# A CIN and MLP kernel on one core: transposes of x, the second half of P and the spread of x change their places in the step

## The chip, the cores and the metric

The kernel runs on one core of one Trainium2 chip. The metric is the device time of one execution in microseconds (us). TensorE multiplies, VectorE (DVE), ScalarE (ACT) and GpSimd (POOL) do the rest, and GpSimd's queue issues the gathers from the tables.

## What is computed

39 embedding tables are looked up for a batch of 1024 rows, 16 numbers for each field. Two CIN layers follow, then three dense layers:

```python
e = jnp.stack([tbl_0[ids[:, 0]], ..., tbl_38[ids[:, 38]]], axis=1)   # 1024 x 39 x 16
for W in (W0, W1):                                                  # 39*39 x 128, 39*128 x 128
    z = jnp.einsum('bmd,bnd->bdmn', X0, Xi).reshape(B, D, M0 * mi)
    Xi = jnp.einsum('bdp,po->bod', z, W)
z = jnp.sum(concatenate(both Xi), axis=-1)                          # 1024 x 256
h = maximum(concatenate([z, dense_ctx]) @ W_top1 + b_top1, 0)
h = maximum(h @ W_top2 + b_top2, 0)
y = h @ W_top3
```

Since the second layer is only wanted summed over d, the kernel first forms P, the product of x (fields by d) with the first layer's output x1 (outputs by d), summed over d for each batch row, and then multiplies P with W1.

## The kernel before

The batch is cut in 32 steps of 32 rows, so that a step has 512 columns (32 rows x 16 d). Four steps make a group. The engines' programs are written out by hand: what stands in a loop body is the order of an engine's queue, and semaphores tie the queues together. The code numbers the steps s.

**Gathers and parts.** GpSimd issues ten indirect DMAs a step (L324) into one of three buffers. ScalarE and VectorE split the fp32 values in three bf16 parts: part_high (L533), part_rest (L666), part_mid (L538), part_low (L671). turn_parts (L678) turns them on VectorE into x3, with fields on the rows. All of this is done for step s + 1 inside step s.

**Picks.** TensorE's pick_first (L333, 128 rows) multiplies x3 with a 0/1 matrix, and ScalarE copies the result into first (copy_first, L545). The seven picks (L338) write the other factor of the products into one of four PSUM banks. Picks 0, 1, 3, 4, 5 and 6 use 64 rows each, one of a pair the upper and one the lower half of the array; pick 2 uses 128. VectorE multiplies each with first (multiply_fields, L692).

**First layer.** Chunks 0, 1, 3 and 4 are split in a high part (round_high, ScalarE, L559) and a low part (take_low, VectorE, L704), and take three matmuls (L361 to L363). Chunk 2 is small (L554, L699, one matmul L357), and chunks 5 and 6 go in fp32 (L366). The sum is in x1_ps; copy_x1 (L565) copies it, turn_x1 (L373) transposes it in four blocks, and copy_x1t (L571) copies that.

**P.** turn_x (L382) transposes 40 rows of first in four blocks into a part of the same PSUM banks that P uses. spread_x (L711, VectorE) multiplies it with a 0/1 pattern into xb. multiply_layers(s, half) (L396) does eight matmuls of 64 rows for each half, and copy_prod (L580, ScalarE) copies the result.

**Layer 2 and the top.** P of a group is multiplied with W1 (L412) in the next steps, and the top layers (L430 to L442) of a group come later still. They are fitted into the seven places fill(s, 0) to fill(s, 6): in three of four steps layer 2 in places 0 to 2, in the fourth step a block of the top layers in each place. The first steps have no fills.

TensorE's order in a step is at L468 to L507, ScalarE's at L621 to L648, VectorE's at L745 to L755. In step s before the change TensorE does: fill 0, turn_x1(s - 1), picks 3 and 4, fill 1, first half of P(s - 1), picks 5 and 6, fill 2, layer1 chunk 0, second half of P(s - 1), chunks 1 and 2, turn_x(s), pick_first(s + 1), picks 0 and 1 of s + 1, chunks 3, 4 and 5, pick 2, chunk 6. VectorE's order in a step is: product 0, product 1, low 0, product 2, low 1, product 3, low 2, product 4, low 3, rest, product 5, low 4, part_low, turn_parts, product 6, spread_x(s). The waits that matter around the change:

```python
turn_x(s):             wait first_ready >= s + 1, prod_ready >= 2 * s
multiply_layers(s, 0): wait x1t_ready >= s + 1, xb_ready >= s + 1
multiply_layers(s, 1): wait prod_ready >= 2 * s + 1
spread_x(s):           wait x_turned >= s + 1
pick_first(s):         wait turned >= s + 1
picks 5 and 6 of s:    wait small_low >= s + 1      # take_low of chunk 2
```

Of the kernel before, what the change touches and what calls it, by code (L numbers as in the profile page):

```python
# [24 lines left out]
STEPS = BATCH // STEP  # L25
# [13 lines left out]
SMALL_AT = 2  # L39
# [97 lines left out]
def build(nc, ids, tables, dense, w0a, w0b, w1, wt1, wt1d, wt2, wt3, b1, b2, select_d, own_d, eye_d, out):  # L137
    with ExitStack() as ctx:
# [191 lines left out]
        def _(pe):  # L330
# [5 lines left out]
            def pick(s, c):  # L336
                half = slice(0, 64) if c in UPPER else slice(64, P) if c in LOWER else slice(0, P)
                nc.tensor.matmul(z_bank(c)[:, :], select[half, 1 + c, :], x3[half, s % 2, :],  # L338
                                 start=True, stop=True).then_inc(picked, 1)
# [30 lines left out]
            def turn_x1(s):  # L370
                pe.wait_ge(x1_ready, s + 1)
                for g in range(BLOCKS):
                    last = nc.tensor.transpose(x1_ps[:, g * P:(g + 1) * P], x1[:, s % 2, g * P:(g + 1) * P],  # L373
                                               eye[:, :])
                last.then_inc(x1_turned, 1)

            def turn_x(s):
                pe.wait_ge(first_ready, s + 1)
                if s:
                    pe.wait_ge(prod_ready, 2 * s)  # L380
                for g in range(BLOCKS):
                    last = nc.tensor.transpose(x_ps[:, g * NM:(g + 1) * NM], first[0:NM, s % 2, g * P:(g + 1) * P],  # L382
                                               eye[0:NM, 0:NM])
                last.then_inc(x_turned, 1)

            def multiply_layers(s, half):
                if half == 0:
                    pe.wait_ge(x1t_ready, s + 1)
                    pe.wait_ge(xb_ready, s + 1)
                else:  # L390
                    pe.wait_ge(prod_ready, 2 * s + 1)
                for i in range(2):
                    g = 2 * half + i
                    for q in range(STRIPS):
                        r = slice(64 * q, 64 * q + 64)
                        last = nc.tensor.matmul(prod_ps[:, q, i * OWNERS * NM:(i + 1) * OWNERS * NM],  # L396
                                                x1t[r, s % 2, g, :],
                                                xb[r, s % 2, g, :, :].rearrange("p b m -> p (b m)"),
                                                start=True, stop=True)
                last.then_inc(prod_done, 1)  # L400
# [16 lines left out]
            def top_layers(u, i):  # L417
                cols, batch = top_columns(u)
                bank_ps = top_bank(u, i)
                if i == 0:  # L420
                    pe.wait_ge(weights_loaded, 16 * WEIGHT_LOADS)
                    pe.wait_ge(dense_ready, 2)
                    pe.wait_ge(outs_ready, TOPS[u][0][-1] + 1)
                if TOPS[u][1]:
                    if i:
                        pe.wait_ge(mlp_copied, MLP * u + i)
                else:
                    pe.wait_ge(mlp_copied, MLP * u + i - (i not in (MLP1, MLP - 1)))
                if i < MLP1:
                    nc.tensor.matmul(bank_ps, wtd_r[:, i * P:(i + 1) * P], dense_r[:, batch], start=True, stop=False)  # L430
                    for layer in range(2):
                        at = WT1_AT + layer * H1 + i * P
                        last = nc.tensor.matmul(bank_ps, weights[:, at:at + P], outs[:, layer, cols],  # L433
                                                start=False, stop=layer == 1)
                elif i < MLP1 + MLP2:
                    for j in range(MLP1):
                        at = WT2_AT + j * H2 + (i - MLP1) * P
                        last = nc.tensor.matmul(bank_ps, weights[:, at:at + P], h1[:, j, cols],  # L438
                                                start=j == 0, stop=j == MLP1 - 1)
                else:  # L440
                    for j in range(MLP2):
                        last = nc.tensor.matmul(bank_ps[0:1, :], wt3_sb[:, j:j + 1], h2[:, j, cols],  # L442
                                                start=j == 0, stop=j == MLP2 - 1)
                last.then_inc(mlp_done, 1)

            def fill(s, i):

                if layer2_in(s) is not None and i < len(L2_FIELDS):
                    at = L2_STEP * (s % GROUP - 1) + sum(L2_FIELDS[:i])
                    layer2(layer2_in(s), at, at + L2_FIELDS[i])  # L450
                if top_block(s, i):
                    pe.wait_ge(outs_ready, s // GROUP - 1)
                    top_layers(*top_block(s, i))
# [14 lines left out]
            for s in range(STEPS):  # L468
                fill(s, 0)
                if s:  # L470
                    turn_x1(s - 1)
                pe.wait_ge(first_ready, s + 1)
                wait_free(s, 0)
                pick(s, 3)
                pick(s, 4)
                fill(s, 1)
                if s:
                    multiply_layers(s - 1, 0)
                wait_free(s, 1)
                wait_free(s, 2)  # L480
                pick(s, 5)
                pick(s, 6)
                fill(s, 2)
                layer1(s, 0)
                fill(s, 3)
                if s:
                    multiply_layers(s - 1, 1)
                layer1(s, 1)
                fill(s, 4)
                layer1(s, 2)  # L490
                turn_x(s)
                if s + 1 < STEPS:
                    wait_free(s, 3)
                    pick_first(s + 1)
                    wait_free(s, 4)
                    wait_free(s, 5)
                    pick(s + 1, 0)
                    pick(s + 1, 1)
                fill(s, 5)
                layer1(s, 3)  # L500
                layer1(s, 4)
                fill(s, 6)
                layer1(s, 5)
                if s + 1 < STEPS:
                    wait_free(s, 6)
                    pick(s + 1, 2)
                layer1(s, 6)  # L507
            end = STEPS - 1
            top_layers(6, 0)
            turn_x1(end)  # L510
            top_layers(6, 1)
            multiply_layers(end, 0)
            top_layers(6, 2)
# [12 lines left out]
        def _(act):  # L526
# [13 lines left out]
            def copy_first(s):  # L540
                act.wait_ge(first_picked, s + 1)
                if s >= 2:
                    act.wait_ge(made, CHUNKS * (s - 1))
                    act.wait_ge(x_turned, s - 1)
                nc.scalar.copy(first[:, s % 2, :].rearrange("p (b d) -> p b d", d=D),  # L545
                               z_bank(-1)[:, :].rearrange("p (d b) -> p b d", d=D)).then_inc(first_ready, 1)
# [74 lines left out]
            for s in range(STEPS):  # L621
                end_fill(s, 0)
                round_high(s, 2)
                if s:
                    copy_x1t(s - 1)
                end_fill(s, 1)
                round_high(s, 3)
                if s + 1 < STEPS:
                    part_high(s + 1)
                if s:  # L630
                    copy_prod(s - 1, 0)
                end_fill(s, 2)
                round_high(s, 4)
                end_fill(s, 3)
                if s + 1 < STEPS:
                    part_mid(s + 1)
                if s:
                    copy_prod(s - 1, 1)
                end_fill(s, 4)
                if s + 1 < STEPS:  # L640
                    copy_first(s + 1)
                end_fill(s, 5)
                if s + 1 < STEPS:
                    round_high(s + 1, 0)
                    round_high(s + 1, 1)
                end_fill(s, 6)
                copy_x1(s)
            end = STEPS - 1  # L648
# [14 lines left out]
        def _(dve):  # L663
# [81 lines left out]
            for s in range(STEPS):  # L745
                for c in range(CHUNKS):
                    if c == 5 and s + 1 < STEPS:
                        part_rest(s + 1)
                    if c == 6 and s + 1 < STEPS:
                        part_low(s + 1)  # L750
                        turn_parts(s + 1)
                    multiply_fields(s, c)
                    if c:
                        take_low(s, c - 1)
                spread_x(s)  # L755


# [52 lines left out]
```

## Time and profile before

| | us |
|---|---|
| median of 3 runs | 460.38 |
| lowest and highest | 459.86, 460.52 |
| the profiled execution | 459.01 |
| its span | 457.2 |
| PE busy, PE weight loads busy | 423.2, 287.2 |
| DVE, ACT, POOL busy | 324.5, 231.1, 304.5 |

All times in rows of the trace are from the start of the span, in us. The profiled execution's own time is 1.8 us longer than the span, and all readings of the trace are made against it. In a row of the timeline, instructions of one kind that follow each other are put together ("x8"), the second number is the time from the first one's start to the last one's end, and brackets hold the idle time of the engine before it with what ended it. Matmuls overlap: the distance of two starts tells more than their durations. PEld is TensorE's weight load.

### The profile page before, as it was taken

The page shows a single profiled execution, that of the slowest core. Times are in us where ns is not written, and L with a number is a line of the kernel's source. Part 1 is how long each engine was busy: PE and PEld are TensorE (multiplying, and loading weights), DVE is VectorE, ACT ScalarE, POOL GpSimd, SP SyncE. Part 2 cuts the span into 40 slices and gives each one's busy share as a digit, 9 for nine tenths or more (in the row PEclk, how much of TensorE's full clock was granted, in tenths as well). Part 3 has the DMA queues.
Part 4 walks back from the last instruction along what each step waited for, and adds up shares of the span by engine and source line. Part 5 has one row for each costly group of instructions (what it writes and reads, how often), then busy time and mean ns, then how long its engine had stood idle before and what let it go on. Part 6 is the DMA issues. An engine that isn't in the chain of part 4 may idle for free.

```text
span 457.2 us, 7147 instructions
## 1 busy us (share of the span) xinstructions
PE 423.2 (93%) x2536; PEld 287.2 (63%) x2536; DVE 324.5 (71%) x524; ACT 231.1 (51%) x460; POOL 304.5 (67%) x324
## 2 busy tenths in 40 slices
PE   4358778899999999999999999999999999999997
PEld 1025444566677666766676766666676676766796
DVE  2577878688876888688876888588877878588400
ACT  1325544455565556455565556455564556455423
POOL 5777777777777777777777777777777777730000
PEclk9768999799999999999999999999999999999999
DMA  7221222200000000000000000000000000000000
GB/s 202 64 55 31 55 55 54 53 8 6 8 7 9 8 6 6 8 8 8 8 6 8 8 6 8 7 8 8 7 8 7 8 8 6 6 5 2 0 1 2
DMA packets 17811, 8.92 MB, mean 20 GB/s; under 512 B 6568, under 2 KB 16944, under 8 KB 17776
## 3 DMA queue, kind: packets, MB, share of 16 engines
q0 software_dynamic: 10240, 2.58, 6.5%
q1 hardware_dynamic: 7536, 5.88, 4.7%
q8 instruction: 21, 0.34, 0.3%
q14 instruction: 14, 0.11, 0.1%
HBM read 8.43 MB, written 0.00 MB: 18 GB/s over the span
## 4 chain that ended last, share of the span: by engine, by line
PE 80%; POOL 12%; issue 4%; ACT 1%; DMA 1%; DVE 0%; POOLq 0%
PE l_ps L412 17%; POOL emb L324 12%; PE x_ps L366 11%; PE prod_ps L396 9%; PE x_ps L361 8%; PE z_ps L338 7%; PE x_ps L362 6%; PE x_ps L363 6%; PE x_ps L373 3%; PE l_ps L438 3%; PE prod_ps L382 2%; PE l_ps L433 2%; PE z_ps L333 2%; PE x_ps L357 1%; ACT x L565 1%
## 5 line engine op out<-in xcount | busy, mean ns | idle before, releaser
L324 POOL DMA_INDIRECT emb<-in_tables,rows_at x320 | 304.3, 951 | 99.8 <-issue 97.2
L692 DVE TENSOR_TENSOR z_ps<-z_ps,first 128x512 f32<-128x512 f32 x160 | 108.6, 697 | 69.8 <-PE z_ps L338 61.7
L704 DVE TENSOR_TENSOR low<-z_ps,high 128x512 fp32r<-128x512 f32 x128 | 87.9, 686 | 5.6 <-ACT high L559 2.4
L559 ACT CAST high<-z_ps 128x512 fp32r<-128x512 f32 x128 | 74.5, 587 | 34.3 <-DVE z_ps L692 34.0
L412 PEld LDWEIGHTS l_ps<-prod,w_sb 128*128 128x128 f32 x624 | 76.3, 191 | 22.3 <-issue 22.0
L412 PE MATMUL l_ps<-prod,w_sb 128*128 128x128 f32 x624 | 84.8, 282 | 0.0
L366 PE MATMUL x_ps<-products,ws_a 128*128 128x512 f32 x128 | 65.9, 598 | 0.0
L361 PE MATMUL x_ps<-high,ws_h 128*128 128x512 f32 x128 | 61.8, 483 | 0.0
L580 ACT COPY prod<-prod_ps 128x640 f32<-128x640 f32 x64 | 44.4, 694 | 32.5 <-PE prod_ps L396 32.5
L396 PE MATMUL prod_ps<-xb,x1t 64*128 64x160 f32 x512 | 52.4, 323 | 5.5 <-ACT prod L580 3.9
L338 PE MATMUL z_ps<-x,select 64*128 64x512 bf16 (+1 forms) x224 | 50.7, 393 | 6.2 <-DVE small L699 3.7
L362 PE MATMUL x_ps<-high,ws_l 128*128 128x512 f32 x128 | 52.3, 408 | 0.0
L363 PE MATMUL x_ps<-low,ws_h 128*128 128x512 f32 x128 | 52.3, 408 | 0.0
L396 PEld LDWEIGHTS prod_ps<-xb,x1t 64*128 64x128 f32 x512 | 36.8, 186 | 20.5 <-issue 7.7
L565 ACT COPY x<-x_ps 128x512 f32<-128x512 f32 x32 | 18.8, 587 | 49.5 <-PE x_ps L366 49.5
L692 DVE TENSOR_TENSOR products<-z_ps,first 128x512 f32<-128x512 f32 x64 | 42.6, 666 | 0.0
L545 ACT COPY first<-z_ps 128x512 f32<-128x512 f32 x32 | 18.8, 587 | 36.0 <-PE z_ps L333 36.0
L361 PEld LDWEIGHTS x_ps<-high,ws_h 128*128 128x128 f32 x128 | 24.9, 195 | 14.6 <-issue 10.5
L366 PEld LDWEIGHTS x_ps<-products,ws_a 128*128 128x128 f32 x128 | 24.2, 192 | 15.4 <-issue 12.1
L711 DVE TENSOR_TENSOR xb<-prod_ps,own 128x624 f32<-128x624 f32 x32 | 25.8, 805 | 8.7 <-PE prod_ps L382 7.1
L338 PEld LDWEIGHTS z_ps<-x,select 64*128 64x128 bf16 (+1 forms) x224 | 12.8, 94 | 30.1 <-issue 24.5
L363 PEld LDWEIGHTS x_ps<-low,ws_h 128*128 128x128 f32 x128 | 25.1, 196 | 6.2
(61 smaller groups left out, 393.2 us busy)
## 6 DMA issues: line engine op xcount, KB each, us to landing
emb<-in_tables,rows_at POOLq DMA_INDIRECT x320, 2.3
w_sb<-in_w SPq DMA_DIRECT2D x3, 640.0 KB, 4.8
weights<-in_wt SPq DMA_DIRECT2D x2, 512.0 KB, 3.9
w_sb<-in_w SPq DMA_DIRECT2D x1, 576.0 KB, 4.4
select_f<-in_select SPq DMA_DIRECT2D x1, 512.0 KB, 3.4
ws_a<-in_w0a SPq DMA_DIRECT2D x1, 448.0 KB, 4.5
ws_b<-in_w0b SPq DMA_DIRECT2D x1, 448.0 KB, 6.6
dense_f<-in_dense SPq DMA_DIRECT2D x1, 384.0 KB, 7.1
```

The costliest lines, as they stand in the source:

```text
L324: pool.indirect_dma_start(emb[0:rows, s % EMBS, j, :], None, tables, bass.IndirectOffsetOnAxis(ap=rows_at[0:rows, s, j:j + 1].bitcast(U32) ...
L338: nc.tensor.matmul(z_bank(c)[:, :], select[half, 1 + c, :], x3[half, s % 2, :], start=True, stop=True).then_inc(picked, 1)
L361: nc.tensor.matmul(x1_ps[:, :], ws_h[:, c, :], high[:, i, :], start=start, stop=False)
L362: nc.tensor.matmul(x1_ps[:, :], ws_l[:, c, :], high[:, i, :], start=False, stop=False)
L363: last = nc.tensor.matmul(x1_ps[:, :], ws_h[:, c, :], low[:, i, :], start=False, stop=stop)
L366: last = nc.tensor.matmul(x1_ps[:, :], ws_a[:, c, :], products[:, s % 2, c - FULL_AT, :], start=start, stop=stop)
L396: last = nc.tensor.matmul(prod_ps[:, q, i * OWNERS * NM:(i + 1) * OWNERS * NM], x1t[r, s % 2, g, :], xb[r, s % 2, g, :, :].rearrange("p b ...
L412: last = nc.tensor.matmul(l2_ps[:, 0:GB], w1_sb[:, m, :], prod[:, g % 2, m, :], start=m == 0, stop=m == NF - 1)
L559: nc.scalar.copy(by_batch(high[:, i % len(SPLIT), :]), product(c)).then_inc(split_high, 1)
L580: nc.scalar.copy(prod[:, g % 2, :, b:b + STEP // 2].rearrange("p m (q b) -> p m q b", q=STRIPS), prod_ps[:, :, 0:2 * OWNERS * NM].rearrang ...
L692: nc.vector.tensor_tensor(to, product(c), by_batch(first[:, s % 2, :]), ALU.mult).then_inc(made, 1)
L704: nc.vector.tensor_tensor(by_batch(low[:, i % len(SPLIT), :]), product(c), by_batch(high[:, i % len(SPLIT), :]), ALU.subtract).then_inc(sp ...
```

## The change

Three pieces move; no instruction is added or taken away. (1) TensorE: turn_x(s) no longer stands behind layer1 chunk 2 of step s, but behind turn_x1(s) in step s + 1, directly ahead of picks 3 and 4. (2) TensorE: the second half of P(s - 1) moves from behind layer1 chunk 0 to behind picks 0 and 1 of step s + 1. On ScalarE its copy moves with it, behind copy_first and round_high for chunk 0. (3) VectorE: spread_x(s) moves from the end of step s to step s + 1, behind the low part of chunk 1 and ahead of product 3.

```diff
@@ tensor
                 fill(s, 0)
                 if s:
                     turn_x1(s - 1)
+                    turn_x(s - 1)
                 pe.wait_ge(first_ready, s + 1)
                 wait_free(s, 0)
                 pick(s, 3)
@@
                 layer1(s, 0)
                 fill(s, 3)
-                if s:
-                    multiply_layers(s - 1, 1)
                 layer1(s, 1)
                 fill(s, 4)
                 layer1(s, 2)
-                turn_x(s)
                 if s + 1 < STEPS:
                     wait_free(s, 3)
                     pick_first(s + 1)
@@
                     pick(s + 1, 0)
                     pick(s + 1, 1)
+                if s:
+                    multiply_layers(s - 1, 1)
                 fill(s, 5)
@@
             turn_x1(end)
+            turn_x(end)
             top_layers(6, 1)
@@ scalar
                 end_fill(s, 3)
                 if s + 1 < STEPS:
                     part_mid(s + 1)
-                if s:
-                    copy_prod(s - 1, 1)
                 end_fill(s, 4)
                 if s + 1 < STEPS:
                     copy_first(s + 1)
+                    round_high(s + 1, 0)
+                if s:
+                    copy_prod(s - 1, 1)
                 end_fill(s, 5)
                 if s + 1 < STEPS:
-                    round_high(s + 1, 0)
                     round_high(s + 1, 1)
@@ vector
                     multiply_fields(s, c)
                     if c:
                         take_low(s, c - 1)
-                spread_x(s)
+                    if s and c == SMALL_AT:
+                        spread_x(s - 1)
+            spread_x(STEPS - 1)
```

SMALL_AT is 2.

## Rows read from the trace of the kernel before

**Rows 1.** The page, part 1: busy us, share of the span and instructions.
```profile
PE 423.2 (93%) x2536; PEld 287.2 (63%) x2536; DVE 324.5 (71%) x524; ACT 231.1 (51%) x460; POOL 304.5 (67%) x324
```

**Rows 2.** The page, part 4: the chain that ended last, by engine.
```profile
PE 80%; POOL 12%; issue 4%; ACT 1%; DMA 1%; DVE 0%; POOLq 0%
```

**Rows 3.** Timeline of step 18 and its neighbours, PE and DVE, and the last L333.
```profile
251.07 0.40 PE L357 MATMUL x_ps<-small,ws_h 128*128 128x512 f32 x1
...
251.40 0.44 PE L382 MATMUL prod_ps<-eye,first 40*128 40x40 f32 x4
...
251.77 0.39 PE L333 MATMUL z_ps<-x,select 128*128 128x512 bf16 x1
251.88 0.81 DVE L711 TENSOR_TENSOR xb<-prod_ps,own 128x624 f32<-128x624 f32 x1
...
252.09 0.39 PE L338 MATMUL z_ps<-x,select 64*128 64x512 bf16 x2
...
252.41 0.51 PE L361 MATMUL x_ps<-high,ws_h 128*128 128x512 f32 x1
...
252.76 0.40 PE L362 MATMUL x_ps<-high,ws_l 128*128 128x512 f32 x1
...
252.99 0.40 PE L363 MATMUL x_ps<-low,ws_h 128*128 128x512 f32 x1
...
256.97 0.60 PE L373 MATMUL x_ps<-eye,x 128*128 128x128 f32 x4
...
257.50 0.39 PE L338 MATMUL z_ps<-x,select 64*128 64x512 bf16 x2
...
257.92 0.70 DVE L692 TENSOR_TENSOR z_ps<-z_ps,first 128x512 f32<-128x512 f32 x1 [1.44 <-PE z_ps L338]
...
261.33 0.40 PE L363 MATMUL x_ps<-low,ws_h 128*128 128x512 f32 x1
...
261.66 0.81 PE L396 MATMUL prod_ps<-xb,x1t 64*128 64x160 f32 x8
...
262.40 0.50 PE L361 MATMUL x_ps<-high,ws_h 128*128 128x512 f32 x1
...
262.61 0.71 DVE L678 STREAM_TRANSPOSE x<-parts 128x512 bf16<-128x512 bf16 x1
...
263.90 0.39 PE L333 MATMUL z_ps<-x,select 128*128 128x512 bf16 x1
...
417.18 0.39 PE L333 MATMUL z_ps<-x,select 128*128 128x512 bf16 x1
```

**Rows 4.** Busy time of each engine, from the product of pick 3 to the turn.
```profile
257.92:263.32 5.40, 5.40 (x41) 4.11 (x41) 5.27 (x10) 3.31 (x7) 4.14 (x5) 1.00 0.08 9
```
The columns are the stretch, its length, PE, PEld, DVE, ACT and POOL busy with their instructions, the granted clock, the DMA share and GB/s.

**Rows 5.** Timeline at step 2, where pick_first waits for VectorE.
```profile
45.55 0.71 DVE L678 STREAM_TRANSPOSE x<-parts 128x512 bf16<-128x512 bf16 x1
...
46.41 0.38 PE L333 MATMUL z_ps<-x,select 128*128 128x512 bf16 x1 [0.24 <-DVE x L678]
```

**Rows 6.** Gathers: page, part 5; page, part 6 (us to landing); timeline, last issue and reader.
```profile
L324 POOL DMA_INDIRECT emb<-in_tables,rows_at x320 | 304.3, 951 | 99.8 <-issue 97.2
...
emb<-in_tables,rows_at POOLq DMA_INDIRECT x320, 2.3
...
403.48 1.02 POOL L324 DMA_INDIRECT emb<-in_tables,rows_at  x1 [0.30 <-issue]
...
412.42 0.46 ACT L533 CAST parts<-emb 128x160 bf16<-128x160 f32 x1
```

**Rows 7.** Timeline of PE around the low clock, and that stretch by engine (columns as above).
```profile
68.86 0.81 PE L396 MATMUL prod_ps<-xb,x1t 64*128 64x160 f32 x8 [1.49 <-ACT prod L580]
...
81.18 1.09 PE L396 MATMUL prod_ps<-xb,x1t 64*128 64x160 f32 x8 [1.25 <-ACT prod L580]
...
83.21 0.63 PE L363 MATMUL x_ps<-low,ws_h 128*128 128x512 f32 x1
...
81.60:88.40 6.80, 6.80 (x23) 4.19 (x22) 5.01 (x8) 2.69 (x6) 5.28 (x6) 0.50 0.40 85
```

## The prediction

> **What bounds the kernel now.** I read the page's busy shares first: TensorE is busy 93% of the span, VectorE 71% [rows 1]. The chain that ended last says the same: 80% of it is PE, and 12% POOL [rows 2]. A busy share is an average, though, and what a re-ordering is worth is decided inside one step, so the main view is the timeline of one step with layer 2 fills [rows 3]. Call T the start of pick_first (L333). It stands at 251.77 and again at 263.90: the step takes 12.13. From 251.77 to the last one, at 417.18, 13 steps took 165.41, or 12.72 each, because each fourth step also carries a block of the top layers.
>
> The reader should see three things in that step. First, TensorE never idles for long: it is the bound. Second, it pays for changing between instructions of 128 rows and of 64 or fewer: from L363 to the next matmul of 128 rows takes 0.23 (L362 to L363 at 252.76 and 252.99), but from L363 to the 64-row L396 0.33 (261.33 to 261.66), and the first fp32 matmul of 128 rows afterwards holds its successor back to 0.35 (252.41 to 252.76) instead of 0.23. Third, VectorE has one long idle time, 1.44 before the product of pick 3 (257.92), and from there until it has turned the next step's parts (262.61 + 0.71 = 263.32) it works without a pause: 5.27 busy in 5.40, with ten instructions [rows 4]. pick_first needs that turn, and comes 0.58 after it. So a second chain stands just under TensorE's own: pick_first, the rest of the step on TensorE, turn_x1, picks 3 and 4, 5.40 of VectorE, pick_first. It takes 11.55 of 12.13, and has 0.58 to spare.
>
> **The change, part by part.**
> Second half of P moved behind picks 0 and 1. Where it leaves: L363 to L361 took 1.07 (261.33 to 262.40), with about 0.35 to the next; without it both are 0.23, which saves 0.96. Where it arrives: pick to L361 to L362 took 0.32 + 0.35 = 0.67. Now pick to L396 takes 0.22 (0.32 less the 0.10 of a switch), the eight matmuls 0.64 (0.74 between 261.66 and 262.40, less a switch at one end), and L361 again 0.35: 1.21, which adds 0.54. TensorE gains 0.42. If nothing is saved at the joint the addition is 0.75; if the eight hide better than they do now, 0.44.
>
> Transposes of x moved before picks 3 and 4. Where they leave: L357 to L333 took 0.70 (251.07 to 251.77), now 0.23: 0.47 saved. Where they arrive: L373 to L338 took 0.53; now L373 to L382 0.53, and L382 to the pick 0.37 - 0.10 = 0.27: 0.27 added. TensorE gains 0.20. Together it has 0.6 less to do in a step, 11.5 instead of 12.13.
>
> Spread of x (L711) moved on VectorE between the low part of pick 1 and the product of pick 3. It needs the transposes, and these stand only behind turn_x1, so VectorE can't use its idle 1.44 for it. From the start of turn_x1: 0.53 to the first transpose, 0.44 until they end, 0.04 until the spread starts (251.40 + 0.44, then 251.88), 0.81 of spread, 0.03: the product of pick 3 starts at 1.85. Before it started at 0.95 (256.97 to 257.92). That is 0.90 later: 0.31 for the transposes, 0.59 for the part of the spread that the wait for pick 3 doesn't cover. Where the spread stood before, it filled time in which VectorE would have waited for the copy of first anyway, so its removal gives nothing back. Bounds of this term: 0.6 if the transposes overlap turn_x1, 1.0 if their 40 rows aren't of one kind with the picks' 64 and cost another switch.
>
> ScalarE: round_high for pick 0 now goes before the copy of P, which is itself later. TensorE wants that copy only for the transposes of the next step, some 3 us on: nothing, and 0 to 0.1 as a bound. The queues of SP and POOL are not touched, no DMA moves, and nobody but first's copy waits for the transposes' later place; that copy has a full step.
>
> The second chain is then 6.15 (T to the product of pick 3) + 0.54 + 0.90 + 5.40 + 0.15 = 13.14. The last 0.15 is the wake-up of pick_first where it waits for VectorE: 45.55 + 0.71 to 46.41 [rows 5]. TensorE's 11.5 no longer sets the step; it stands still for some 1.6 before pick_first. The step goes from 12.13 to 13.14: **1.0 more**.
>
> Steps 9 to 31: 22 steps, of which 17 have this shape or the same with a longer front part: 17.0. In the other 5 the top layers' blocks stand ahead of and between the picks; both chains are near each other there, and I take 0 (bounds 0 and 1.0). Steps 0 to 8: four steps without fills are paced by the gathers at ten times 1.25 (0.95 each [rows 6] and 0.30 of issue), and the new chain there, without the fill, comes to some 12.9: 0.5 each, 2.0; three of the next four steps 1.0 each; and 0.8 for another stretch of low clock (below; bounds -2 and +5). Together 5.8. Last step: 0.54 + 0.27 - 0.47 = 0.35. Tail: turn_x1 and the transposes are followed by a spread that P now waits for: 0.5 (between 0.3 and 0.9). Sum: 17.0 + 5.8 + 0.35 + 0.5 = 23.65. The profiled execution took 459.01 (span 457.2), so 482.7; the median of the runs is 1.37 above it, so **484**.
>
> **The rivals.**
> *TensorE stays the bound.* The switches saved, 0.6 a step, would be the whole effect if the VectorE chain had 1.6 to spare. It can't gain more than the gathers allow: the last one is issued at 403.48 and lands 2.3 later, 405.8, while its first reader starts at 412.42 [rows 6]: 6.6 at most, and 31 times 0.6 would exceed that. With 0.9 in the last step, less 0.3 in the tail: about 453. For it speaks the 93%; against it, the 0.58 to spare, against 1.44 of new work on that chain. It decides if the product of pick 3 moves by less than 0.58 - 0.15 = 0.43 against pick_first.
> The Trainium skill, TensorEngine Tiling, section Key Properties, says that changing the tiling mode drains TensorE, while changing just the tile does not. By that rule alone four drains a step go and this rival is the outcome; the trace agrees that there is such a price, 0.10 at each side of a group.
>
> *The clock falls with the new idle time.* TensorE ran at half clock (1.2 GHz) from 81.6 to 88.4, right behind an idle 1.25 before L396; an idle 1.49 at 67.4 had no such effect [rows 7]. The new idle 1.6 lies between or above. At the low level L363 takes 0.63 instead of 0.40, so a stretch that covers eight to sixteen such matmuls on the way from pick_first to turn_x1 costs 1.6 to 3.2. If it follows in half of the 17 steps: 484 + 8 x 2 = 500. For it speaks that pattern; against it, that only one fall of this kind is seen in a run full of gaps of 0.3 to 1.5 in its first steps.
>
> *Half the loss.* If the joint of P costs little and the transposes partly hide behind turn_x1 (0.44 and 0.6, with 0.05 of wake-up), the step grows by 0.5: 8.5 + 3.5 + 0.6 = 12.6, or 473.
>
> *The change doesn't do what it says*, in that transposes and picks of unlike sizes still can't stand together: 0.1 more a step, 487. This lies with my forecast.
>
> **How the numbers follow.** Forecast 0.57, clock 0.18, half the loss 0.12, TensorE still the bound 0.10, and 0.03 that gains and losses cancel. The range has to hold 8 in 10: it drops the gains and the worst of the clock, 468 to 504. The forecast's own range is 477 to 490. A difference under 0.2% can't be told here from none. Faster 0.10, same 0.03, slower 0.87.
>
> **What the changed profile would show.** Right: in a step with layer 2, L333 to L333 is 13.1; L711 starts at once when L382 ends, with an idle VectorE ahead of it and the product of pick 3 straight behind; from there to the turn 5.4 without a pause; TensorE idle some 1.5 before L333, released by VectorE's turn; the chain that ended last runs through VectorE; the last gather as before at 403.5, and its reader later than 412.4. Wrong: L333 without idle time before it, or steps of 12.5, the gathers' pace. The clock's part shows in the granted clock behind 88.4: 1.00 throughout if I am right. The joint shows in L396 following L338 by 0.22.

## The result, and the profile after

The changed kernel takes 478.61 us (median of 4 runs, 478.41 to 480.64) against 460.12 for the kernel before: a ratio of 1.0411, with a 95% interval of 1.0381 to 1.0441. It is slower by 4.1%. The profiled execution took 478.7 us, its span is 476.9, so 19.7 more than before.

The page's busy shares and the chain that ended last, to be held against [rows 1] and [rows 2]:

```profile
PE 410.3 (86%) x2536; PEld 287.8 (60%) x2536; DVE 321.6 (67%) x524; ACT 227.8 (48%) x460; POOL 304.3 (64%) x324
...
PE 56%; DVE 31%; issue 6%; POOL 4%; ACT 2%; DMA 1%
```

TensorE's busy time falls by 13 us, which fits its fewer changes between kinds of instruction (an estimate: 0.6 in each of 22 steps is 13). Its share falls from 93% to 86%, and a third of the chain now runs through VectorE, which was not on it at all. The timeline of the step from 261.76 to 274.75, PE, ACT and DVE, answers to [rows 3]:

```profile
260.90 0.71 DVE L679 STREAM_TRANSPOSE x<-parts 128x512 bf16<-128x512 bf16 x1
...
261.76 0.38 PE L333 MATMUL z_ps<-x,select 128*128 128x512 bf16 x1 [1.30 <-DVE x L679]
262.07 0.39 PE L338 MATMUL z_ps<-x,select 64*128 64x512 bf16 x2
...
262.30 0.71 PE L396 MATMUL prod_ps<-xb,x1t 64*128 64x160 f32 x8
...
262.94 0.50 PE L361 MATMUL x_ps<-high,ws_h 128*128 128x512 f32 x1
...
267.48 0.60 PE L373 MATMUL x_ps<-eye,x 128*128 128x128 f32 x4
268.01 0.31 PE L382 MATMUL prod_ps<-eye,first 40*128 40x40 f32 x2
268.11 0.39 PE L338 MATMUL z_ps<-x,select 64*128 64x512 bf16 x1
...
268.16 0.29 PE L382 MATMUL prod_ps<-eye,first 40*128 40x40 f32 x2
268.29 0.39 PE L338 MATMUL z_ps<-x,select 64*128 64x512 bf16 x1
268.49 0.81 DVE L712 TENSOR_TENSOR xb<-prod_ps,own 128x624 f32<-128x624 f32 x1 [1.49 <-PE prod_ps L382]
...
269.22 0.69 DVE L693 TENSOR_TENSOR z_ps<-z_ps,first 128x512 f32<-128x512 f32 x1
...
273.89 0.71 DVE L679 STREAM_TRANSPOSE x<-parts 128x512 bf16<-128x512 bf16 x1
...
274.75 0.38 PE L333 MATMUL z_ps<-x,select 128*128 128x512 bf16 x1 [1.30 <-DVE x L679]
```

Four things are to be seen. The step takes 12.99 instead of 12.13. VectorE still stands idle for 1.49 ahead of the spread (L712): the idle time that the spread might have filled is there as before, because what the spread waits for comes at the end of it. The product of pick 3 (L693) starts 7.46 after pick_first, where it started at 6.15. And TensorE waits 1.30 before L333 for VectorE's turn of the parts (L679). The chain that ended last, in the same step, runs through VectorE from the spread to the turn and then to pick_first (rows between are left out):

```profile
268.49 0.81 DVE xb L712
269.30 0.61 DVE z_ps L693
...
273.63 0.24 DVE parts L672
...
273.89 0.72 DVE x L679
274.62 0.14 issue
274.75 0.38 PE z_ps L333
```

The stretch from the product of pick 3 to the turn, by engine, answers to [rows 4]. The second row is the stretch from 74.3 nearly to the end, for its granted clock. The columns are as there:

```profile
269.22:274.61 5.39, 4.23 (x30) 3.18 (x29) 5.26 (x11) 2.46 (x5) 4.17 (x5) 1.00 0.11 6
...
74.30:476.00 401.70, 365.51 (x2359) 263.95 (x2358) 276.59 (x448) 200.66 (x411) 249.69 (x265) 1.00 0.07 8
```

VectorE's part is the same 5.4 without a pause. Both stretches hold nine instructions of it, from the product of pick 3 to the turn; the tenth that [rows 4] counts is the next product, which starts 0.07 ahead of the turn's end, and the eleventh here is the end of the spread. TensorE, which worked through the whole stretch before, is now busy for 4.23. The granted clock is full in both rows. At the end of the run the gathers don't matter any more: against [rows 6] the last is issued one microsecond later, and its reader starts 27 us behind it instead of 9.

```profile
404.43 0.92 POOL L324 DMA_INDIRECT emb<-in_tables,rows_at  x1 [0.30 <-issue]
...
431.65 0.47 ACT L534 CAST parts<-emb 128x160 bf16<-128x160 f32 x1
```

### The profile page after: what moved, and what is told of

It reads as the page before. It is cut to its first block, busy times and chain, and to the rows that moved or that the text cites. A ratio compares the mean times of both kernels' runs of the same rounds, so it can differ in the third digit from the quotient of the medians.

```text
span 476.9 us, 7147 instructions
## 1 busy us (share of the span) xinstructions
PE 410.3 (86%) x2536; PEld 287.8 (60%) x2536; DVE 321.6 (67%) x524; ACT 227.8 (48%) x460; POOL 304.3 (64%) x324
## 4 chain that ended last, share of the span: by engine, by line
PE 56%; DVE 31%; issue 6%; POOL 4%; ACT 2%; DMA 1%
PE x_ps L366 12%; PE l_ps L412 7%; DVE low L705 7%; DVE z_ps L693 5%; DVE xb L712 5%; PE x_ps L361 5%; PE z_ps L338 5%; DVE small L700 4%; POOL emb L324 4%; PE prod_ps L396 4%; PE x_ps L363 4%; PE x_ps L362 4%; DVE x L679 4%; PE x_ps L373 3%; PE l_ps L438 3%
## 5 line engine op out<-in xcount | busy, mean ns | idle before, releaser
L693 DVE TENSOR_TENSOR z_ps<-z_ps,first 128x512 f32<-128x512 f32 x160 | 108.4, 696 | 59.9 <-PE z_ps L338 36.5
L560 ACT CAST high<-z_ps 128x512 fp32r<-128x512 f32 x128 | 75.6, 591 | 58.8 <-DVE z_ps L693 58.2
L338 PE MATMUL z_ps<-x,select 64*128 64x512 bf16 (+1 forms) x224 | 56.5, 396 | 8.7 <-DVE small L700 6.9
L361 PE MATMUL x_ps<-high,ws_h 128*128 128x512 f32 x128 | 59.2, 463 | 0.0
L712 DVE TENSOR_TENSOR xb<-prod_ps,own 128x624 f32<-128x624 f32 x32 | 25.8, 808 | 49.3 <-PE prod_ps L382 49.3
L396 PE MATMUL prod_ps<-xb,x1t 64*128 64x160 f32 x512 | 49.1, 310 | 3.5 <-DVE xb L712 3.3
L546 ACT COPY first<-z_ps 128x512 f32<-128x512 f32 x32 | 18.7, 585 | 62.3 <-PE z_ps L333 62.3
L333 PE MATMUL z_ps<-x,select 128*128 128x512 bf16 x32 | 12.5, 390 | 41.8 <-DVE x L679 41.8
L396 PEld LDWEIGHTS prod_ps<-xb,x1t 64*128 64x128 f32 x512 | 39.7, 188 | 9.6 <-ACT x1t L572 4.2
L693 DVE TENSOR_TENSOR products<-z_ps,first 128x512 f32<-128x512 f32 x64 | 42.6, 666 | 0.0
L333 PEld LDWEIGHTS z_ps<-x,select 128*128 128x128 bf16 x32 | 3.1, 96 | 54.2 <-issue 45.9
L338 PEld LDWEIGHTS z_ps<-x,select 64*128 64x128 bf16 (+1 forms) x224 | 17.3, 99 | 29.0 <-issue 28.1
```

Of the source, the lines that this page charges most:

```text
L361: nc.tensor.matmul(x1_ps[:, :], ws_h[:, c, :], high[:, i, :], start=start, stop=False)
L560: nc.scalar.copy(by_batch(high[:, i % len(SPLIT), :]), product(c)).then_inc(split_high, 1)
L693: nc.vector.tensor_tensor(to, product(c), by_batch(first[:, s % 2, :]), ALU.mult).then_inc(made, 1)
L712: nc.vector.tensor_tensor(xb[:, s % 2, :, :, 0:NF], x_ps.rearrange("p (g m) -> p g m", m=NM)[:, :, 0:NF].unsqueeze(2).broadcast_to([P, BLO ...
```

## The experiments

The theory is the forecast's: one chain sets the step, from pick_first through TensorE's order to the transposes of x, the spread, VectorE's 5.4 us and back to pick_first. The rivals: TensorE's own work or its switches set the step; the moved half of P is what costs; or VectorE's total work does. A step is measured here from one copy of first on ScalarE (L545 or L546, 0.4 behind pick_first) to the next, in steps with layer 2. All ratios are to the kernel before, timed on the same chip.

**x_only: the transposes and the spread alone.** P and its copy stand as in the kernel before.

```diff
@@ against the changed kernel
                 fill(s, 3)
+                if s:
+                    multiply_layers(s - 1, 1)
                 layer1(s, 1)
@@
                     pick(s + 1, 1)
-                if s:
-                    multiply_layers(s - 1, 1)
                 fill(s, 5)
@@ scalar
                     part_mid(s + 1)
+                if s:
+                    copy_prod(s - 1, 1)
                 end_fill(s, 4)
                 if s + 1 < STEPS:
                     copy_first(s + 1)
-                    round_high(s + 1, 0)
-                if s:
-                    copy_prod(s - 1, 1)
                 end_fill(s, 5)
                 if s + 1 < STEPS:
+                    round_high(s + 1, 0)
                     round_high(s + 1, 1)
```

> The kernel before with the transposes of x and the spread moved as in the change, while the second half of P keeps its old place. Theory (the chain pick_first, turn_x1, spread, VectorE's 5.4 us, pick_first sets the step): the product of pick 3 comes 0.79 later than before against pick_first, so a step with layer 2 takes 6.15 + 0.79 + 5.39 + 0.15 = 12.48 instead of 12.13, and the run 468 to 470 us. Rival (TensorE's own work and its switches set the step): 0.2 a step is saved, 454 to 456 us. If the moved half of P is what costs, this run stands at 460.

469.73 us, ratio 1.0202 (1.0151 to 1.0252). Two copies of first of x_only:

```profile
167.40 0.59 ACT L546 COPY first<-z_ps 128x512 f32<-128x512 f32 x1 [1.18 <-remote]
...
179.87 0.59 ACT L546 COPY first<-z_ps 128x512 f32<-128x512 f32 x1 [1.19 <-remote]
```

12.47 a step, where 12.48 was worked out. So both moves cost in such a step: 0.34 by the transposes with the spread, and 12.99 - 12.47 = 0.52 by P, which is just what P adds between pick_first and turn_x1. The move of P can't be run by itself: turn_x, in its old place, waits for the copy of P's second half, which would then come behind it. Its share is therefore the difference of two runs.

**pe_fill: more work in TensorE's idle time.** Four matmuls ahead of pick_first in the 20 steps with layer 2.

```diff
                     wait_free(s, 3)
+                    for i in range(4 if layer2_in(s) is not None else 0):
+                        nc.tensor.matmul(z_bank(-1)[:, :], select[:, 0, :],
+                                         select[:, 0:4, :].rearrange("p c r -> p (c r)"), start=True, stop=True)
                     pick_first(s + 1)
```

> The changed kernel with four more matmuls of 128 rows and 512 columns (0.21 each, 0.85 in all) directly ahead of pick_first in the 20 steps with layer 2; they write the bank that pick_first then overwrites. Theory (TensorE stands still there for 1.3 to 1.5 us until VectorE has turned the parts): no change, 478 to 479 us, with the idle time before L333 down to some 0.5. Rival (TensorE is the bound): 17 us more, 495 us. The clock should stay full, as it does now.

477.6 us, ratio 1.0374 (1.0337 to 1.041): no slower than the changed kernel. The timeline of PE in pe_fill, with the added matmuls at L493 (three of the four records are there):

```profile
167.70 0.40 PE L357 MATMUL x_ps<-small,ws_h 128*128 128x512 f32 x1
...
168.16 0.81 PE L493 MATMUL z_ps<-select 128*128 128x512 bf16 x3
...
169.31 0.39 PE L333 MATMUL z_ps<-x,select 128*128 128x512 bf16 x1 [0.33 <-DVE x L682]
```

The idle time before L333 fell from 1.30 to 0.33, and pick_first still waits for VectorE. 20 times 0.85 us of work cost nothing: TensorE isn't the bound of these steps.

**spread_half: half of the spread.** Two of the four column blocks are left out, so that part of P's values is missing; TensorE does all it did.

```diff
-                    xb[:, s % 2, :, :, 0:NF],
+                    xb[:, s % 2, 0:2, :, 0:NF],
...
+            nc.vector.memset(xb[:, :, 2:4, :, 0:NF], 0.0)
```

> The changed kernel, but the spread covers two of the four column blocks of x (the other half of xb stays zero, so half of P is left out in its value, not in TensorE's work). Theory: the spread takes 0.4 instead of 0.81 and all of the difference is on the chain; 17 steps become 0.39 shorter, 12.60 instead of 12.99, and the others by up to as much: 467 to 472 us. Rival (what costs is the new order on TensorE, and the spread is hidden): 478.6 us unchanged.

469.49 us, ratio 1.0207 (1.0178 to 1.0235), 9 us less than the changed kernel. The spread and two copies of first in spread_half:

```profile
258.70 0.59 ACT L546 COPY first<-z_ps 128x512 f32<-128x512 f32 x1 [2.37 <-remote]
...
265.02 0.48 DVE L712 TENSOR_TENSOR xb<-prod_ps,own 128x312 f32<-128x312 f32 x1 [1.49 <-PE prod_ps L382]
...
271.37 0.59 ACT L546 COPY first<-z_ps 128x512 f32<-128x512 f32 x1 [2.37 <-remote]
```

The spread became 0.33 shorter (0.48 instead of 0.81; 0.4 had been expected), the step 0.32 (12.67). In these steps all of the difference is on the chain.

**after_early_turn: the turn one chunk earlier.** This was meant as the remedy.

```diff
-                    if c == 5 and s + 1 < STEPS:
+                    if c == 4 and s + 1 < STEPS:
                         part_rest(s + 1)
-                    if c == 6 and s + 1 < STEPS:
+                    if c == 5 and s + 1 < STEPS:
                         part_low(s + 1)
                         turn_parts(s + 1)
```

> The changed kernel, with the parts of the next step made and turned one chunk earlier on VectorE (rest ahead of the product of pick 4, low and turn ahead of the product of pick 5), so that one product and one low part, 1.2 to 1.3 us, leave the chain to pick_first. Theory: the chain drops to about 12.0, TensorE's own 11.5 and then the gathers' pace of 12.52 set the step: 452 to 458 us, less than the kernel before. Rival (TensorE's order costs, not VectorE's): 478 us.

492.31 us, ratio 1.0707 (1.0678 to 1.0736). It went the other way: 14 us slower than the changed kernel. The rows of after_early_turn around the end of the chain:

```profile
269.38 0.71 DVE L679 STREAM_TRANSPOSE x<-parts 128x512 bf16<-128x512 bf16 x1
...
270.60 0.67 DVE L705 TENSOR_TENSOR low<-z_ps,high 128x512 fp32r<-128x512 f32 x1
...
271.33 0.39 PE L338 MATMUL z_ps<-x,select 64*128 64x512 bf16 x2 [1.81 <-DVE low L705]
```

The turn does come earlier, and pick_first no longer waits for it. But picks 0 and 1 write the banks of chunks 4 and 5, so they wait for the low part of chunk 4 and the product of chunk 5, and those two had been put behind the turn. I had followed the chain to its last wait and not asked what stands next. Whether another order of the nine instructions would help was not run.

**after_early_parts: three of the nine moved into VectorE's idle times.** Rest, low and turn (some 1.4 us) go to where VectorE waits for pick 2 and for the transposes.

```diff
@@ scalar
                 round_high(s, 3)
-                if s + 1 < STEPS:
-                    part_high(s + 1)
...
-                if s + 1 < STEPS:
-                    part_mid(s + 1)
...
                     round_high(s + 1, 1)
+                if s + 2 < STEPS:
+                    part_high(s + 2)
+                    part_mid(s + 2)
@@ vector
-                    if c == 5 and s + 1 < STEPS:
+                    if c == SMALL_AT and s + 1 < STEPS:
                         part_rest(s + 1)
-                    if c == 6 and s + 1 < STEPS:
-                        part_low(s + 1)
-                        turn_parts(s + 1)
                     multiply_fields(s, c)
                     if c:
                         take_low(s, c - 1)
+                    if c == SMALL_AT and s + 1 < STEPS:
+                        part_low(s + 1)
+                        turn_parts(s + 1)
```

> The changed kernel with the parts of the next step made in VectorE's idle times: rest ahead of the product of pick 2, low and turn behind the low part of pick 1, ahead of the spread; ScalarE makes high and mid right behind round_high of picks 0 and 1. Theory: 1.44 us leave the chain between the spread and pick_first, the idle time before L333 goes, a step with layer 2 falls from 12.99 to TensorE's own 11.5 to 11.6, and what is left is the gathers' pace of 12.52 on average: 452 to 457 us, below the kernel before. Rival (TensorE's order itself is dear): 475 us or more. The last run moved the turn only, and then picks 0 and 1 waited 1.8 us for the low part of pick 4, which stood behind it; if that wait shows here too, VectorE's total is what costs.

457.82 us, ratio 0.9935 (0.991 to 0.9959): 20.8 us less than the changed kernel, which was timed on another chip, and 0.65% less than the kernel before. That is 0.8 above the range I had expected. The steps with layer 2 came out as expected, but the first two copies of first are 17.9 apart, where the changed kernel took 13.4; the next run shows such a loss too. A reader that waits for its gather, two copies of first, and the last gather with its reader, in the timeline of after_early_parts:

```profile
181.24 0.46 ACT L534 CAST parts<-emb 128x160 bf16<-128x160 f32 x1 [0.57 <-DMA emb<-in_tables,rows_at]
...
204.34 0.58 ACT L546 COPY first<-z_ps 128x512 f32<-128x512 f32 x1 [1.53 <-remote]
...
215.89 0.58 ACT L546 COPY first<-z_ps 128x512 f32<-128x512 f32 x1 [1.54 <-remote]
...
403.71 0.92 POOL L324 DMA_INDIRECT emb<-in_tables,rows_at  x1 [0.30 <-issue]
...
407.04 0.48 ACT L534 CAST parts<-emb 128x160 bf16<-128x160 f32 x1
```

Its chain that ended last, by engine:

```profile
PE 68%; POOL 21%; issue 8%; ACT 1%; DMA 1%; DVE 1%; POOLq 0%
```

The step is 11.55, which is TensorE's own work with the switches saved, as worked out (11.5). VectorE is nearly off the chain (1%), though its work is the same: its total never was the bound. The last gather has its reader 3.3 us behind it, hardly more than a landing (2.3 in [rows 6]). From 181 to 381 ScalarE waits for a gather in seven steps, while in the kernel before it waits for none behind 81. So the gathers now set the pace over a group of steps, and here the gain ends.

**before_early_parts: the same remedy for the kernel before.**

> The kernel before with the same move of the parts as in after_early_parts. Theory: there TensorE sets the step and VectorE's chain has 0.58 us to spare, so its relief is worth nothing: 12.13 a step with layer 2, 459 to 461 us. If the parts' place were worth something by itself, this run would fall to some 455.

464.14 us, ratio 1.0091 (1.0069 to 1.0113). Steps with layer 2 take 12.13 to 12.15, as they did: the relief of VectorE is worth nothing where TensorE sets the step. But the run is 4 us longer. Its first two copies of first:

```profile
22.27 0.58 ACT L545 COPY first<-z_ps 128x512 f32<-128x512 f32 x1 [1.80 <-PE z_ps L333]
...
41.28 0.59 ACT L545 COPY first<-z_ps 128x512 f32<-128x512 f32 x1 [3.83 <-PE z_ps L333]
```

19.0 from the first to the second, where the kernel before took 13.2. Parts that are made earlier want their gather earlier. I had expected 459 to 461 and left this wait out.

**before_parts_from6 and after_parts_from6: the remedy from step 6 on.** In both, the parts up to step 5 are made in the old places.

```diff
-                if s + 2 < STEPS:
+                if 5 < s + 2 < STEPS:
                     part_high(s + 2)
                     part_mid(s + 2)
```

> before_early_parts, with the early making of the parts only from step 6 on. before_early_parts lost 4 us, all of it ahead of step 9: its steps with layer 2 took the same 12.13, but step 0 had to wait for the second gather (19.0 from the first copy of first to the second instead of 13.2). If that start is the whole loss, this run stands at the kernel before's time, 459 to 461 us; if the early parts cost something in every step, 463 us or more.

465.38 us, ratio 1.011 (1.0078 to 1.0143). I had expected 460: the loss doesn't go away with the first step. The first readers of the new order, in before_parts_from6:

```profile
94.34 0.46 ACT L533 CAST parts<-emb 128x160 bf16<-128x160 f32 x1 [6.13 <-DMA emb<-in_tables,rows_at]
...
96.15 1.12 PE L373 MATMUL x_ps<-eye,x 128*128 128x128 f32 x4 [5.61 <-ACT x L565]
```

The gather that is wanted some 5 us sooner isn't there, once: ScalarE stands 6.13 for it, with copy_x1 behind it, and TensorE 5.61. TensorE is then granted half its clock (1.2 GHz) from 95.8 to 102.6, which is part of the loss. After that the steps are 12.13 again. In both places where the switch was tried, at the start and from step 6 on, the gathers had no lead; a later place was not run.

> after_early_parts, from step 6 on only. There the run was paced by the gathers at its end (the last landed at some 406, its reader started at 407), so a better start should bring nothing: 456 to 458.5 us. If the start was a loss of its own, 453 to 454 us.

458.63 us, ratio 0.9971 (0.9954 to 0.9988), as expected no better than after_early_parts: at the end of the run the gathers decide in both. The last one is issued at 403.67 and read at 406.99 here.

**spread_late: the spread one chunk later.**

```diff
-                    if s and c == SMALL_AT:
+                    if s and c == SMALL_AT + 1:
                         spread_x(s - 1)
```

> The changed kernel with the spread one chunk later, behind the low part of chunk 2 instead of ahead of the product of pick 3. Theory: the spread stays on VectorE's chain in full (0.81 + 0.03), while now 0.5 of it is covered by the wait for pick 3: a step with layer 2 takes 13.3 instead of 12.99, 483 to 488 us. Rival (only the wait of the spread for the transposes costs, not its own time): 13.0 or less a step, 478 us or less.

502.32 us, ratio 1.0919 (1.0884 to 1.0954). The direction is the theory's, and so is the plain step with layer 2: its copies of first are 13.24 apart, against 12.99. But the time lies 14 us above the range I had expected. In the step before each block of the top layers the copies are 13.67 apart, and around the blocks themselves 14.1 to 15.6 instead of 13.16. The rows of spread_late show two things that I had left out:

```profile
181.24 0.81 PE L396 MATMUL prod_ps<-xb,x1t 64*128 64x160 f32 x8 [0.92 <-DVE xb L712]
...
194.69 0.81 PE L396 MATMUL prod_ps<-xb,x1t 64*128 64x160 f32 x8 [1.70 <-DVE xb L712]
...
195.40:198.80 3.40, 3.40 (x15) 2.74 (x12) 1.94 (x4) 1.53 (x3) 2.48 (x4) 0.51 0.06 5
```

TensorE itself waits for the spread, ahead of the first half of P: 0.92 in a plain step, and 1.70 in the step whose place fill(s, 1) holds a block of the top layers. And four of the six waits of 1.70 are followed by a stretch at half clock (1.2 GHz), as the third row shows. The four intervals of copies with such a stretch are 15.4 to 15.6 long, those two without 14.1, so the clock makes some 5.5 of the 24 us (an estimate from these intervals). The rest is spread over all steps, and I have no run that separates it.

**x_at_picks01: transposes ahead of VectorE's idle times.** The kernel before, with one group of small instructions joined elsewhere: the transposes go behind picks 0 and 1, the spread behind the low part of pick 0.

```diff
@@ against the kernel before
                 layer1(s, 2)
-                turn_x(s)
                 if s + 1 < STEPS:
...
                     pick(s + 1, 1)
+                turn_x(s)
                 fill(s, 5)
@@ vector
                     if c:
                         take_low(s, c - 1)
-                spread_x(s)
+                    if s and c == 1:
+                        spread_x(s - 1)
+            spread_x(STEPS - 1)
```

> The kernel before with only the transposes of x moved behind picks 0 and 1 of the next step (64-row neighbours too, but ahead of VectorE's idle times), and the spread behind the low part of pick 0; P keeps its old place. Theory: two switches a step go, 0.2 us, and the spread lies in idle time; 11.93 a step with layer 2, chain 11.9: 454 to 457 us. Rival (any spread ahead of the product of pick 3 lengthens the chain by 0.8): 470 us.

455.81 us, ratio 0.9897 (0.9861 to 0.9932), within the expected range.

> x_at_picks01 again with five rounds, as the fastest version so far: 455 to 456.5 us, 0.985 to 0.993 of the kernel before; steps with layer 2 of 11.9 to 12.1.

456.2 us, ratio 0.9914 (0.9887 to 0.9941). The step in both, and the joint, in x_at_picks01:

```profile
262.73 0.39 PE L338 MATMUL z_ps<-x,select 64*128 64x512 bf16 x2 [0.16 <-issue]
...
262.83 0.59 ACT L545 COPY first<-z_ps 128x512 f32<-128x512 f32 x1 [0.67 <-DVE products L692]
...
262.96 0.39 PE L382 MATMUL prod_ps<-eye,first 40*128 40x40 f32 x4
...
274.94 0.59 ACT L545 COPY first<-z_ps 128x512 f32<-128x512 f32 x1 [0.87 <-remote]
```

12.1 here, and 11.9 in the step before, against 12.13 in both; why the second saves so little is open. The transposes follow the picks by 0.23, without the 0.10 of a switch. This is the fastest version of the study. It joins the same kinds of instruction as the change does, but its transposes are done early in the step, and the spread lies where VectorE would wait for pick 2 (0.81 in the changed kernel, none here).

> Both: transposes behind picks 0 and 1, spread behind the low part of pick 0, and the parts made early. Theory: TensorE's 11.93 a step sets the pace, so the same as x_at_picks01 within 1 us, 454 to 457 us, with up to 1 us more where the last gather is needed earlier.

459.91 us, ratio 0.9993 (0.9972 to 1.0014): with both, what the joint gives is lost again. The steps with layer 2 are 11.9 apart, no longer than in x_at_picks01, but the first two copies of first are 18.2 apart instead of 13.3, as ScalarE waits 6.73 for a gather. I had expected up to 1 us for it, and the run is 4 us longer; the term that I left out is the same as in before_early_parts.

## Why the prediction was right, and where its sizes were off

The time lay 5.4 us under the forecast of 484, inside the range, and went the way that was forecast, by the mechanism that was forecast. Each term against the trace:

| term | forecast | measured |
|---|---|---|
| P between pick_first and turn_x1 | 0.54 | 0.52 (267.48 - 261.76 = 5.72, before 5.20) |
| transposes and spread, turn_x1 to the product of pick 3 | 0.90 | 0.79 (269.22 - 267.48 = 1.74, before 0.95) |
| VectorE to the turn, and the wake-up | 5.40 + 0.15 | 5.39 + 0.14 |
| a step with layer 2 | 13.14 | 12.99 |
| 17 such steps | 17.0 | 14.5 |
| 5 steps with top layers | 0 | 0.45 (13.16 instead of 13.07) |
| steps 0 to 8, with what stands ahead of them | 5.8 | 3.9 |
| last step | 0.35 | 0.22 |
| tail | 0.5 | 0.67 |
| sum, on the span | 23.65 | 19.7 |

Two terms were too large. The first is the 0.90: the product of pick 3 does not start 0.03 behind the end of the spread, as I had added it up, but 0.08 before it (268.49 + 0.81 = 269.30, against 269.22). The trace of the kernel before has such an overlap too, in the row behind a turn, but not between all rows of VectorE:

```profile
250.47 0.71 DVE L678 STREAM_TRANSPOSE x<-parts 128x512 bf16<-128x512 bf16 x1
251.11 0.65 DVE L692 TENSOR_TENSOR products<-z_ps,first 128x512 f32<-128x512 f32 x1
```

0.11 to 0.15 in each of 17 steps makes most of the miss in the span. The second is the start. The last L333 of that part stands at 139.69, where it stood at 135.83:

```profile
139.69 0.38 PE L333 MATMUL z_ps<-x,select 128*128 128x512 bf16 x1
```

So the start cost 3.9 instead of 5.8. 1.0 of the 3.9 stands ahead of the first pick_first (21.03 instead of 20.04), which nothing in the change moves. The two steps that in the kernel before held the half clock of [rows 7] took 13.63 and 13.71, and take 12.77 and 12.99 now: 1.6 less, which I had not added up. The others cost 4.5 more, with two falls of the clock of their own among them (0.51 from 57.1 to 60.5, and 0.50 from 70.8 to 74.2). Where these falls come differs from run to run, so how this part of the sum comes out is in part chance. A last 1.4 of the 5.4 is in neither term: I had put the median 1.37 above the profiled execution, and it lay 0.1 below.

From 74.3 on, with 1.3 of idle time in each of 20 steps, the clock stayed at the full level: the second rival didn't come in the steps for which it was stated. It was a fair one, for in [rows 7] an idle 1.25 stood ahead of a fall, and in spread_late waits of 1.70 were followed by falls. Nor did the first rival come: pe_fill shows that TensorE had room, and spread_half that VectorE had none. TensorE's saving itself was real: after_early_parts shows 11.55 instead of 12.13 a step, and before_early_parts, with the parts in the same places and TensorE's old order, stays at 12.13. The Trainium skill, TensorEngine Tiling, Key Properties, says that a change of the tiling mode drains TensorE. This case's trace agrees as far as there is a price: 0.10 at a change, and 0.58 less a step with the groups joined. That price says what TensorE's work costs, not what the step takes.

What the forecast did not look at was how near a remedy lay. The first one I tried was none.

## What to carry to other kernels

Before an engine is given work "in its idle time", ask what the work waits for: an idle time that ends with event E can't take work that starts with event E. When instructions of the bounding engine are put in a better order, look at the chain through the other engines that closes the loop to the next step, and count its slack (here 0.58 us) against everything that the new order puts on it, not against what it saves. And when a wait is removed, name the one that stands behind it: here picks 0 and 1, 1.8 us later.

## What the hardware showed that I had not expected

In the changed kernel the transposes of x and picks 3 and 4 overlap out of order. The program has four transposes (40 rows), pick 3 (upper 64 rows, with the wait) and pick 4 (lower 64 rows, without one). In the timeline above, one L338 starts at 268.11, between the second and the third transpose, and the other at 268.29; the order is the same in all 31 steps. In the trace the weight load of the early one carries no wait, that of the late one does, so the early one must be pick 4, on the half of the array that the transposes don't use: by its start it overtook two transposes and pick 3.

Only the starts are out of order. spread_late has the same overlap, and there VectorE has nothing else to do, so its product of pick 3 shows when the picks count as done:

```profile
178.22 0.39 PE L338 MATMUL z_ps<-x,select 64*128 64x512 bf16 x1
...
178.40 0.39 PE L338 MATMUL z_ps<-x,select 64*128 64x512 bf16 x1
...
178.82 0.70 DVE L693 TENSOR_TENSOR z_ps<-z_ps,first 128x512 f32<-128x512 f32 x1 [1.71 <-PE z_ps L338]
```

That product waits for the first of the two increments that the picks give their semaphore. Pick 4's row ends at 178.61, but both increments stand behind the end of pick 3 (178.78), at 178.80 and 178.83, and the product starts at 178.82. So it is in all 31 steps of both runs, and the counting of picks, on which every product rests, stays right. The Trainium skill (TensorE: Matmul & The Clock Gate, Part 3) says that matmuls are strictly in the order of the program, in start and in end. For the starts the trace differs, and the measurement decides; for the completions it agrees with the increments here. In x_at_picks01, where the picks stand ahead of the transposes, nothing is overtaken.
